# One transformer layer on one core: the calls of every engine written out in a new order

## The diff under test

Every loop over rounds is replaced by a list of calls written out, one for each engine, in another order than the loop gives. Buffers, banks, semaphores and arithmetic are the same. `low_parts` is split into `low_part(b, c)`, and the GpSimd loops over `w2` and `w1`, `w3` become `w2_raw_low`, `w2_low` and `wide_low`, so that other calls can stand between their pieces; two waits of GpSimd on `part_lo_s` are dropped, and some waits are added where the loop's order had made them needless. The core of the diff (of the lists only the part up to the first feed-forward chunk, and SP's):

```diff
@@ SP
-            for r in ROUNDS:
-                if has(r):
-                    load_max(r)
-                if has(r + 1):
-                    for c in range(DC):
-                        load_stacks(r + 1, c)
-                if r < 0:
-                    late_loads()
-                if has(r - 2):
-                    store(r - 2)
-            store(NB - 1)
+            for k in range(0, 2):
+                load_stacks(0, k)
+            late_loads()
+            load_max(0)
+            for k in range(0, 2):
+                load_stacks(1, k)
+            load_max(1)
...
@@ ACT
                 if b >= 1:
+                    act.wait_ge(qk_ps, DC * b)
                     act.wait_ge(v_ps, b)
...
                     act.wait_ge(pv_group, NG * (b - 1))
+                    act.wait_ge(mem_ps, b - 1)
...
-                    act.wait_ge(w1_lo_s, 4)
+                    act.wait_ge(fly, 4)
...
+            split_max(0)
+            split_parts(1, 0)
+            evac_lin(0, 0)
+            for k in range(0, 2):
+                exp_head(0, k)
+            evac_lin(0, 1)
+            for k in range(2, 8):
+                exp_head(0, k)
+            exp_elu(1)
+            exp_head(0, 8)
+            evac_hT(2)
+            for k in range(9, 11):
+                exp_head(0, k)
+            evac_att(0, 0)
...
@@ POOL
+            for k in range(0, 2):
+                rope_sums(1, k)
+            ln_power(2)
+            negative_part(1)
+            low_part(1, 0)
+            butterfly(pool, 0)
+            norm_linear(0)
+            low_part(1, 1)
+            butterfly(pool, 1)
+            ln_power(3)
+            w2_low()
+            hid_low(0)
...
@@ DVE
             first_rope_sum(1)
+            gate_weights()
+            first_negative_part()
             low_hT(1)
             first_low_part(1)
-            first_negative_part()
+            features(0)
             row_maxima(0, (0, 1))
-            features(0)
...
+            row_maxima(0, (13,))
+            rope_product(1, 0)
+            row_maxima(0, (14,))
+            row_maxima(0, (15,))
+            rope_product(1, 1)
+            low_max(0)
+            rope_product(1, 2)
+            memory_strips(0)
+            rope_product(1, 3)
+            ln_statistics(2)
...
+            combine(0, 0)
+            row_maxima(1, (0,))
+            row_maxima(1, (1,))
+            combine(0, 1)
+            row_maxima(1, (2,))
+            combine(0, 2)
+            row_maxima(1, (3,))
+            row_maxima(1, (4,))
+            ln_statistics(3)
+            memory_strips(1)
+            row_maxima(1, (5,))
+            ln_normalise(3)
...
@@ PE
             def project_v(b, tt):
+                pe.wait_ge(hT_hi_s, b + 1)
+                pe.wait_ge(hT_lo_s, b + 1)
...
+            transpose_max(0)
+            memory(0)
+            read_memory(0, 0)
+            for k in range(0, 2):
+                shifted_scores(0, k)
+            read_memory(0, 1)
...
+            shifted_scores(0, 13)
+            scores(1, (0, 1))
+            for k in range(14, 16):
+                shifted_scores(0, k)
+            transpose_features(1)
+            scores(1, (2,))
+            scores(1, (3,))
+            for k in range(0, 2):
+                product_v(0, 3, k)
+            residual_in(0)
+            project_qk(2, 0)
+            project_out(0, 0)
+            scores(1, (4,))
+            project_out(0, 1)
...
```

More of the change, by code:

```diff
@@ L460, in _ @@
             evac_v(0)
+            exp_elu(0)
             split_wide(0)
-            exp_elu(0)
-            for u in range(2):
-                evac_hadamard(u)
+            evac_hadamard(0)
+            evac_v(1)
             split_wide(1)
-            evac_v(1)
             evac_kfT(0)
[L468 to L509, removed]
-                    evac_att(r, 1)
-                if has(r + 1):
-                    evac_kfT(r + 1)
-                if has(r):
-                    evac_att(r, 2)
-                if r == 0:
-                    split_w2()
@@ new lines, in _ @@
+            split_max(1)
+            split_parts(2, 0)
+            split_hid(1)
+            exp_elu(2)
+            split_hid(2)
+            ffn_tanh(3)
+            for k in range(0, 2):
+                exp_head(1, k)
+            evac_lin(1, 0)
+            ffn_tanh(4)
+            for k in range(2, 4):
+                exp_head(1, k)
+            split_hid(3)
+            exp_head(1, 4)
+            evac_hT(3)
+            exp_head(1, 5)
+            ffn_tanh(5)
+            evac_lin(1, 1)
@@ new lines, in _ @@
+            split_hid(6)
+            ffn_tanh(7)
+            evac_x2(1)
+            evac_h2T(1)
+            split_hid(7)
+            ffn_tanh(8)
+            split_parts(3, 0)
+            for k in range(9, 11):
+                ffn_tanh(k)
+            split_max(2)
+            evac_v(3)
+            exp_head(2, 0)
+            split_hid(8)
+            evac_lin(2, 0)
+            exp_head(2, 1)
+            ffn_tanh(11)
+            split_hid(9)
+            for k in range(2, 4):
+                exp_head(2, k)
@@ new lines, in _ @@
+            evac_lin(2, 1)
+            exp_head(2, 4)
+            split_hid(10)
+            exp_head(2, 5)
+            exp_elu(3)
+            exp_head(2, 6)
+            split_hid(11)
+            exp_head(2, 7)
+            for k in range(12, 14):
+                ffn_tanh(k)
+            exp_head(2, 8)
+            evac_att(2, 0)
+            for k in range(9, 11):
+                exp_head(2, k)
+            split_parts(3, 1)
+            exp_head(2, 11)
+            ffn_tanh(14)
+            exp_head(2, 12)
@@ L520, in _ @@
+            split_hid(27)
+            ffn_tanh(29)
+            split_hid(28)
+            ffn_tanh(30)
+            split_hid(29)
+            ffn_tanh(31)
+            for k in range(30, 32):
+                split_hid(k)
         @block.gpsimd
@@ L586, in _ @@
[L586 to L613 removed]
+            for k in range(0, 2):
+                w2_raw_low(k)
@@ new lines, in _ @@
+            shifted_scores(1, 13)
+            scores(2, (0, 1))
+            shifted_scores(1, 14)
+            ffn_down(3)
+            scores(2, (2,))
+            shifted_scores(1, 15)
+            scores(2, (3,))
+            residual_in(1)
+            for k in range(0, 2):
+                product_v(1, 3, k)
+            project_out(1, 0)
+            ffn_up(7, 0)
+            scores(2, (4,))
+            scores(2, (5,))
+            memory(2)
+            project_out(1, 1)
+            scores(2, (6,))
@@ new lines, in _ @@
+            scores(2, (14,))
+            scores(2, (15,))
+            ffn_down(6)
+            for k in range(0, 2):
+                ffn_up(10, k)
+            transpose_max(2)
+            ffn_down(7)
+            ffn_up(11, 0)
+            for k in range(0, 2):
+                project_v(3, k)
+            ffn_up(11, 1)
+            shifted_scores(2, 0)
+            read_memory(2, 0)
+            for k in range(1, 3):
+                shifted_scores(2, k)
+            ffn_up(12, 0)
+            read_memory(2, 1)
@@ new lines, in _ @@
+            scores(3, (4,))
+            for k in range(0, 2):
+                product_v(2, 3, k)
+            for k in range(0, 2):
+                ffn_up(15, k)
+            scores(3, (5,))
+            scores(3, (6,))
+            for k in range(0, 2):
+                project_out(2, k)
+            ffn_down(12)
+            scores(3, (7,))
+            scores(3, (8,))
+            ffn_down(13)
+            memory(3)
+            scores(3, (9,))
+            scores(3, (10,))
+            transpose_rows(6)
```

724 lines of the change are left out of this document (535 added, 189 removed).

## The program it belongs to

```python
x = x + attn(layernorm(x), Wq, Wk, Wv, Wo, gate)
x = x + ffn(layernorm(x), W1, W2, W3)

def attn(h):                       # 16 heads of 16
    q, k, v = h @ Wq.T, h @ Wk.T, h @ Wv.T
    q, k = q * cos + rotate_half(q) * sin, k * cos + rotate_half(k) * sin
    qf, kf = elu(q) + 1, elu(k) + 1
    mem_out = (qf @ (kf.T @ v)) / (qf @ kf.sum(rows))       # per head
    attn = softmax(q @ k.T / 4) @ v                         # per head
    g = sigmoid(gate)
    return (g * mem_out + (1 - g) * attn) @ Wo.T

def ffn(h):                        # 1024 hidden
    hidden = fwht(silu(h @ W1.T) * (h @ W3.T))              # Walsh-Hadamard over 1024
    return hidden @ W2.T
```

## The kernel as it stood

| what | value |
|---|---|
| median of 2 runs | 224.52 us (223.52 to 225.53) |
| the profiled execution | 223.35 us, of it span 221.3 us |
| busy share of the span | PE 88%, DVE 67%, ACT 45%, POOL 42% |
| mean granted TensorE clock | 0.969 of full speed |

### Its profile

How to read it: one execution, slowest core, us unless ns; L and a number is a source line. 1 busy time by engine, 2 the same in 40 slices (tenths; PEclk the granted TensorE clock), 3 DMA queues, 4 the chain that set the end, 5 groups by cost and what they waited for, 6 DMA issues and landing times.

```text
span 221.3 us, 4078 instructions
## 1 busy us (share of the span) xinstructions
PE 194.2 (88%) x1476; PEld 165.2 (75%) x1476; DVE 148.9 (67%) x329; ACT 99.2 (45%) x199; POOL 93.1 (42%) x84
## 2 busy tenths in 40 slices
PE   7898897599983999999869999996789999869893
PEld 3495897365862999878759998875688977649892
DVE  6599999864779684668598764387987344754341
ACT  3347533477702336874024258860125678133230
POOL 7729998990003993341036821320112231122232
PEclk9999999959999799999997999999999999999999
DMA  6989700005400000054000000424000100000101
GB/s 197 360 332 219 211 1 0 9 0 147 124 24 0 1 6 3 2 148 124 21 3 0 0 10 0 134 64 144 0 3 6 47 3 1 0 0 3 47 3 47
DMA packets 12639, 13.54 MB, mean 61 GB/s; under 512 B 1388, under 2 KB 11852, under 8 KB 12620
## 3 DMA queue, kind: packets, MB, share of 16 engines
q1 hardware_dynamic: 11292, 12.10, 18.3%
q10 hardware_dynamic: 1328, 1.19, 1.9%
HBM read 5.71 MB, written 1.05 MB: 31 GB/s over the span
## 4 chain that ended last, share of the span: by engine, by line
PE 49%; issue 25%; DVE 11%; POOL 11%; ACT 1%; DMA 1%; POOLq 1%; DVEq 0%; ACTq 0%
PE exp_bank L964 5%; PE score_bank L946 5%; POOL hid_lo L558 5%; DVE rowmax_pad L674 4%; PE score_bank L1055 4%; PE score_bank L1112 3%; PE exp_bank L1055 3%; PE pv_bank L981 3%; PE down_bank L1077 3%; POOL w_lo L577 3%; PE misc_bank L1014 2%; PE score_bank L1059 2%; DVE prod L685 2%; PE down_bank L1081 2%; PE misc_bank L893 2%
## 5 line engine op out<-in xcount | busy, mean ns | idle before, releaser
L558 POOL TENSOR_TENSOR hid_lo<-wide_raw,hid_hi 128x256 fp32r<-128x256 f32 x32 | 24.0, 752 | 67.2 <-ACT hid_hi L410 67.2
L674 DVE TENSOR_REDUCE rowmax_pad<-score_bank 128x2 f32<-128x512 f32 x64 | 42.6, 681 | 12.2 <-PE score_bank L946 12.2
L375 ACT ACTIVATE prob<-exp_bank 128x512 f32<-128x512 f32 x64 | 37.0, 601 | 17.1 <-PE exp_bank L964 16.6
L946 PE MATMUL score_bank<-k_stack,q_stack 128*128 128x256 f32 x128 | 28.7, 315 | 8.9 <-DVE rowmax_pad L674 8.9
L964 PE MATMUL exp_bank<-q_stack,k_stack 128*128 128x256 f32 x128 | 27.5, 318 | 3.0 <-DMA q_stack<-nmT_lo 2.2
L946 PEld LDWEIGHTS score_bank<-k_stack,q_stack 128*128 128x128 f32 x128 | 20.6, 199 | 11.6 <-DVE rowmax_pad L674 8.3
L964 PEld LDWEIGHTS exp_bank<-q_stack,k_stack 128*128 128x128 f32 x128 | 19.9, 203 | 10.2 <-ACT prob L375 4.9
L782 DVE SCALAR_TENSOR_TENSOR wide_raw<-wide_raw,score_bank 128x256 f32<-128x256 f32 x16 | 6.7, 419 | 25.1 <-ACT wide_raw L404 25.1
L539 POOL TENSOR_TENSOR roped<-prod 128x512 f32<-128x512 f32 x6 | 7.6, 1270 | 33.1 <-DVE prod L685 33.1
L1077 PE MATMUL down_bank<-w_hi,hid_hi 128*128 128x256 f32 x64 | 17.4, 295 | 1.5 <-ACT hid_hi L410 1.4
L1055 PE MATMUL exp_bank<-h2T_hi,w_hi 128*128 128x256 f32 x64 | 17.0, 287 | 0.0
(11 more groups left out here) (142 smaller groups left out, 502.5 us busy)
## 6 DMA issues: line engine op xcount, KB each, us to landing
q_stack<-part_hi SPq DMA_DIRECT2D x16, 128.0 KB
k_stack<-part_hi SPq DMA_DIRECT2D x14, 128.0 KB
xs<-in_x SPq DMA_DIRECT2D x4, 256.0 KB, 3.1
prob<-in_w2T SPq DMA_DIRECT2D x1, 1024.0 KB, 8.6
wide_raw<-in_w1T SPq DMA_DIRECT2D x1, 1024.0 KB, 10.7
wide_raw<-in_w3T SPq DMA_DIRECT2D x1, 1024.0 KB, 12.0
q_stack<-part_lo SPq DMA_DIRECT2D x8, 128.0 KB
out_y<-xs SPq DMA_DIRECT2D x8, 128.0 KB, 1.8
```

The lines of the kernel that those rows point to most:

```text
L375: act.activation(prob[:, h % 8], exp_bank[h % 2][:], ACT.Exp, scale=SCALE).then_inc(prob_s, 1)
L558: pool.tensor_tensor(hid_lo[:, n % 3, :], ffn_work[n % 3], hid_hi[:, n % 3, :].bitcast(F32), ALU.subtract).then_inc(hid_lo_s, 1)
L674: dve.tensor_reduce(rowmax[:, h, :], score_bank[h % 2][:], AX.X, ALU.max).then_inc(rowmax_s, 1)
L946: mm = pe.matmul(bank[:, tt, :], q_stack[:, h, tt * P:tt * P + P], k_stack[:, h, :], start=True, stop=True)
```

## On the chip

New time over old: 0.917, so faster.

The changed kernel takes 206.45 us (median of 11 runs, 205.11 to 207.85), the kernel before 225.58 us on the same chip (10 runs): a ratio of 0.917, 95% interval 0.913 to 0.922, faster. The profiled execution of the kernel after took 207.85 us (span 205.7), the slowest of the 11 and 1.4 us above their median, so its stages together are longer than those of a median execution.

What follows compares the result with a forecast made beforehand. TensorE was taken as nearly the bound in the middle stages, losing time to waits. Stages 72.4 + 39.5 + 40.0 + 49.6 made a 201.5 us span; 2.05 and 1.2 more gave 204.5, stated as 204, range 196 to 216.

Steps and rivals of the forecast that it cites:

- Until `transpose_max(0)`: Start of the kernel: reordered lists bring `transpose_max(0)` from 37.73 to about 35.1, 2.6 us gained.
- To the first shifted score: From `transpose_max(0)` to the first exponential: 0.98 us until the low half is sent, 2.23 us landing, reaching 38.3 against 42.03.
- Exponentials, to the start of `combine(0, 0)`: Batch 0, ScalarE's list from 38.3: 11 heads (6.1 us) and other activations let `combine(0, 0)` start at 47.9.
- `combine(0, 0)` to `transpose_max(1)`: From 47.9, VectorE needs 21.8 us plus 2.5 us beside GpSimd; `transpose_max(1)` at 72.4 against 80.84.
- The term for the combines beside GpSimd: Before `transpose_max(1)`: two-input operations of the combines can each wait for a GpSimd operation, 2.5 us in all (bounds 0 and 4).
- only as a rival: Layer norm of batch 0: `xn` locked out by GpSimd's `w2_low`, 4.1 us more, time 207.6; chance 0.10.
- the prediction's own sign of being wrong: Layer norm of batch 0: an `xn` of over 2 us, where 0.4 us an operation would show the forecast right.
- Middle stages: The two stages after `transpose_max(1)`: losses of 2.5 us each instead of 6.0 and 6.2, giving 39.5 and 40.0 us.
- Last stage: After the last `transpose_max`: 42.1 us of work plus 7.5 us lost (bounds 5 and 11) instead of 10.9, giving 49.6 us.
- The reason given for the middle stages: Middle stages: waits for maxima go, as VectorE's 32.9 and 28.4 us fit into 39; `project_out`'s 0.82 us wait stays.
- VectorE did not become the bound: Rival, three later stages: VectorE's fixed order brings back losses of 6.0, 6.2 and 10.9 us, time 214; chance 0.18.
- no `ffn_down` shows among TensorE's waits: Rival, feed-forward: TensorE waits at each of 32 `ffn_down` for its hidden half; at 0.85 us each, 231; chance 0.06.

Runs made afterwards that it cites:

- the run with the one-input operation: The changed kernel with `w2_low` written as a GpSimd operation with one tensor input (minimum with zero), same place and size: 207.18 us, ratio 0.924.

## Afterwards

### Why the prediction was right or wrong

It said 204 and got 206.45, inside its range. The steps, by the profile:

- **Until `transpose_max(0)`:** 35.1 forecast, 36.35 measured. `gate_weights` cost nothing (0.16, 0.18 and 0.17 us), the maxima behind the second began at about 25.9, close to the 25.7 forecast. The 9.0 us from there were 10.5. (25.7 and 9.0 make 34.7; the other 0.4 us of the 35.1 had no term.)
- **To the first shifted score:** 38.3 forecast, 39.75 measured; the distance of 3.2 us was 3.4. Right.
- **Exponentials, to the start of `combine(0, 0)`:** 9.6 us forecast, 10.2 measured. ScalarE's wait of 1.06 us for `butterfly(0)` was left out; the rest was some 0.5 us shorter than priced.
- **`combine(0, 0)` to `transpose_max(1)`:** this is the step that failed. Forecast 24.5 us, measured 31.15. VectorE's busy time there is 27.5 us against 21.8. The term for the combines beside GpSimd, 2.5 us (bounds 0 and 4), measured 1.9 in the two operations and held. The other 4.0 us are `xn`, to which the sum gave nothing. That wait stood in the text only as a rival, at 4.1 us and with a chance of 0.10, and it came true, and with it the prediction's own sign of being wrong, an `xn` of over 2 us. The `xn` of the earlier trace rows had been read as a pass for all of its kind, when it was one only for its own neighbour. A second thing was put at nothing: VectorE, which was to find its work waiting, stood idle for 3.6 us, 2.3 of them for scores, while TensorE's granted clock in this stretch was 0.89.
- **What the wait cost beyond itself** had no term: with `w2_low` moved the stage gave back 5.3 us, not 4.0, as TensorE ran at a granted clock of 1.00 behind the norm and not at 0.85.
- **Middle stages:** 39.5 and 40.0 forecast, 38.89 and 38.58 measured. Losses of 2.5 us each were put in; TensorE's listed waits there are 0.6 and 0.5 us. Before, they were 4.5 us for row maxima and 2.2 for the last `combine`, in the two stages together; the prediction had let the second stay, and it went too.
- **Last stage:** 49.6 forecast, 47.14 measured, at the lower bound of the loss (5.0 of 42.1 + 5.0). TensorE waits 0.4 us in it. What is left is 3.4 us behind the last matmul (202.3 to 205.7), alike before (217.8 to 221.3).

The span is 205.7 against a forecast of 201.5, a miss of 4.2 us. The time missed by only 2.45, as the forecast laid the median 2.5 us above the span (its own sum makes 204.7, stated as 204) and it lies 0.75 above. That the sum came close is luck: the last three steps paid back 4.5 us of the 8.7 that the first four missed. The reason given for the middle stages, fewer waits for maxima, is seen in the waits (8.9 to 1.7 us). That rope products behind the norm and early scores make it is only half shown: undoing the scores costs 3.5 us in the new order, while in the old one the rope products alone cost time, and with the scores still more. Undoing the rope products in the new order was not tried. Which share the feed-forward calls have, which now stand singly between heads, stays open.

Of the other rivals, VectorE did not become the bound in the later stages, and no `ffn_down` shows among TensorE's waits.

### What to carry to other kernels

Before a GpSimd operation of some microseconds is placed, look at what VectorE does in that stretch: put it where VectorE reads PSUM or reduces, behind the short operation on the path, or cut it into pieces. A wait of TensorE can be paid again in its clock, as 4.0 us became 5.3 here, so price both. Such a clock can also differ between two executions of the same calls, so compare several before a short stretch is put down to an edit. In a kernel of in-order queues, one move taken alone tells little about a whole order: what frees a bank for the next queue has to move with it.

### What was not expected of the hardware

The keeping-out goes both ways. GpSimd's `part_lo` took 2.27 us beside VectorE's `features` and 1.28 elsewhere in the same run. VectorE's operations on a 128x4 tile took 1.23 and 1.00 us beside GpSimd's `w2_raw_low`, and 0.16 and 0.17 without it. Row maxima (0.68 us) were the same beside GpSimd as without it.

TensorE's granted clock did not follow from the calls alone: from about 54 us to `xn`, with the same calls ahead of it, it was 0.83 in two profiles (the changed kernel, and `w2_low` behind the norm) and 1.00 in the run with the one-input operation (54.70 to 63.32).
